# One more state pair weighed on VectorE, a left-over token added outside TensorE, and a new order in the first loop

## What was changed

State pair 6 moves from TensorE to VectorE: its two states and the two of pair 7 are weighed by four operations, three of them in place in PSUM. The left-over token's values are read broadcast over their sequence's 32 rows, and VectorE weighs them in as it takes the values' sum out of PSUM; the division by the softmax's sum comes where the result is added to x. The first queries are made in the block ahead of the loop, and the left-over token's keys, which stood there, are made during the loop's first two steps. The order of the lists changes on all engines.

```diff
-BY_DVE = 7
+BY_DVE = (6, 7)
...
+    def dve_weigh(dve, Z, k, i):
+
+        n = 2 * BY_DVE[k] + i
+        w = w_st[:, Z % CB, n:n + 1]
+        dve.wait_ge(S["scan_done"], NST * Z + n + 1)
+        if k == 0 and i == 0:
+            dve.wait_ge(S["y_full"], NPE * (Z + 1))
+        else:
+            dve.wait_ge(S["y_state"], NACC * Z + 2 * k + i)
+        if k == 1 and i == 1:
+            if Z >= CB:
+                dve.wait_ge(S["pj_full"], filled("wo", 2 * (Z // CB - 1) + 1))
+            dve.scalar_tensor_tensor(out=yg[:, Z % CB, :], in0=gV[k][:, i, :], scalar=w, in1=ps_y[:, :],
+                                     op0=ALU.mult, op1=ALU.add).then_inc(S["y_read"], 1)
+        else:
+            dve.scalar_tensor_tensor(out=ps_y[:, :], in0=gV[k][:, i, :], scalar=w, in1=ps_y[:, :],
+                                     op0=ALU.mult, op1=ALU.add).then_inc(S["y_state"], 1)
...
         if A is not None:
-            dve.wait_ge(S["p_ready"], A + 1)
-            if A:
-                dve.wait_ge(S["pT_full"], A)
-            dve.reciprocal(rinv[:, :], rsum[:, :])
-            dve.tensor_scalar(plm[:, :], shifted[:, SHIFT - GB * A:SHIFT - GB * A + P], pr[:, L - 1:L], None,
-                              ALU.mult).then_inc(S["plm_ready"], 1)
...
         if Z is not None:
             dve_scan(dve, Z, 6)
+            dve_weigh(dve, Z, 0, 0)
+            dve_weigh(dve, Z, 0, 1)
             dve_scan(dve, Z, 7)
...
-            dve.tensor_copy(pT[:, :], ps_m[:, 0:3 * P]).then_inc(S["pT_ready"], 1)
+            dve.tensor_copy(pT[:, :], ps_m[:, 0:2 * P]).then_inc(S["pT_ready"], 1)
...
+            dve.scalar_tensor_tensor(out=o_sb[:, :], in0=left_n[A % 2][:, :], scalar=pr[:, L - 1:L], in1=ps_m[:, 0:D],
+                                     op0=ALU.mult, op1=ALU.add).then_inc(S["o_ready"], 1)
...
+            dve.scalar_tensor_tensor(out=xcur[A % 2][:, :], in0=ps_m[:, D:2 * D], scalar=rinv[:, 0:1], in1=xcur[A % 2][:, :],
+                                     op0=ALU.mult, op1=ALU.add).then_inc(S["x_added"], 1)
```

TensorE's list of a step (waits and the bodies of transposes left out):

```diff
         if A is not None:
             pe_scores(pe, A)
-        if C is not None:
-            pe_sums(pe, C)
+            if A == 0:
+                v["left"].products(pe)
+            if A == 1:
+                v["left"].turns(pe)
             pe_keys(pe, A, 0)
-            pe_gram(pe, A, 0)
+            pe_out(pe, sc - 2, 1)
...
-            pe_keys(pe, A, 1)
+            pe_states(pe, J, 0)
+            pe_gram(pe, C, 1)
             pe_project(pe, "delta", J)
-            pe_gram(pe, C, 1)
...
-            pe.transpose(ps_m[:, 2 * P:3 * P], plm[:, :], ident[:, :]).then_inc(S["pT_full"], 1)
+            pe_keys(pe, A, 1)
             pe_project(pe, "x", J)
-            pe_states(pe, Z, 6)
-            pe_keys(pe, A, 2)
...
             pe_gram(pe, C, 2)
             pe_key_sums(pe, C)
-            pe_project(pe, "gate", J)
...
-            pe.matmul(ps_m[:, 0:D], pT[:, 2 * P:3 * P], left_n[:, :], start=False, stop=True,
-                      skip_group_check=True).then_inc(S["pv_full"], 1)
-            pe_gram(pe, C, 3)
-            pe_states(pe, J, 0)
...
+            pe_project(pe, "gate", J)
+            pe_keys(pe, A, 2)
+            pe_gram(pe, C, 3)
...
+            pe_keys(pe, A, 3)
+            pe_out(pe, sc - 2, 0)
             pe_finish(pe, C)
...
-            pe_keys(pe, A, 3)
+            pe_gram(pe, A, 0)
+            pe_sums(pe, C)
```

The new class Left holds the left-over token's key products, roots, transposes and sums, each a short function with the semaphores it had before, that TensorE, ScalarE, GpSimd and VectorE call in steps 0 and 1:

```diff
+    def products(self, pe):
...
+        pe.matmul(self.bank[:, 0:D], self.ones_b[0:3, :], self.kbias[0:3, 0, :], start=True, stop=False)
+        for dc in range(DC):
+            pe.matmul(self.bank[:, 0:D], self.left_T[:, dc, :], self.w_k[:, dc, :], start=False, stop=(dc == DC - 1))
+        for dc in range(DC):
+            last = pe.matmul(self.bank[:, D:2 * D], self.left_T[:, dc, :], self.wv1[:, dc, :], start=(dc == 0), stop=(dc == DC - 1))
+        last.then_inc(self.s_pe, 1)
```

More of the change, by code:

```diff
@@ L33 @@
 BY_POOL = (1, 2, 3, 4, 5)
-BY_DVE = 7
-BY_PE = tuple(q for q in range(NPAIR) if q not in BY_POOL and q != BY_DVE)
+BY_DVE = (6, 7)
+BY_PE = tuple(q for q in range(NPAIR) if q not in BY_POOL and q not in BY_DVE)
 NPE = len(BY_PE)
@@ L38 @@
 NSUM = NADD + 1
+NACC = 2 * len(BY_DVE) - 1
 H = 16
@@ L148, in loop1_tiles @@
     epi = sb("epi", [P, D])
-    left_n = sb("left_n", [P, D])
-    shifted = sb("shifted", [P, 2 * SHIFT + GB])
+    left_n = [sb(f"left_n{i}", [P, D]) for i in range(2)]
     pairmask = sb("pairmask", [P, 2])
@@ L260, in _ @@
             sp.dma_start(w_oT[:, :, :], a["h_woT"]).then_inc(in_w, 16)
[L261 to L264, removed]
         @block.gpsimd
@@ L288, in _ @@
             last.then_inc(s_pe, 1)
[L289 to L300, removed]
+            pe.wait_ge(s_act, 3)
+            pe.wait_ge(S["xT_in"], 16)
+            for ec in range(DC):
+                if ec:
+                    pe.wait_ge(S["pj_act"], ec)
+                for dc in range(DC):
+                    last = pe.matmul(ps_p, m_qk[:, dc, ec * P:(ec + 1) * P], xT[:, dc, :], start=(dc == 0), stop=(dc == DC - 1))
+                last.then_inc(S["pj_full"], 1)
         @block.scalar
@@ L348, in _ @@
             dve.wait_ge(in_cols, 32)
[L349 to L353, removed]
+            link(dve.tensor_scalar(kbias[:, 0, :], hi_b, ident[:, 0:1], None, ALU.mult))
@@ L365, in _ @@
[L365 to L371, removed]
+    v["left"] = Left(locals(), sem("left_steps"))
@@ new lines, with __init__, store, turns @@
+class Left:
+    def __init__(self, own, own_steps):
+        (self.left_T, self.kl, self.kl2, self.kl3, self.kl_n, self.kl_j, self.vl, self.kst, self.ls, self.lr, self.w_k, self.wv1, self.ones_b,
+         self.kbias, self.epi, self.ident, self.roots, self.ks_all, self.a_neg, self.w_st, self.d_vec, self.b_x, self.b_gh, self.db_x, self.c0,
+         self.s_act, self.s_dve, self.s_pe, self.s_pool, self.s_left, self.s_set, self.in_cols, self.in_k, self.vleft) = (own[k] for k in (
+             "left_T kl kl2 kl3 kl_n kl_j vl kst ls lr w_k wv1 ones_b kbias epi ident roots ks_all a_neg w_st d_vec b_x b_gh db_x c0 "
+             "s_act s_dve s_pe s_pool s_left s_set in_cols in_k vleft").split())
+        self.bank, self.turned = own["ps_s"], own["ps_t"]
+        self.s_own = own_steps
+    def store(self, sp, nc):
+        sp.wait_ge(self.s_act, 6)
+        with nc.allow_non_contiguous_dma(reason="the left tokens' values, sixteen at a time"):
+            sp.dma_start(self.vleft.rearrange("h b c d -> b c h d"),
+                         self.vl.rearrange("p (c h d) -> p c h d", c=DC, h=HH)).then_inc(self.s_left, 16)
+        sp.wait_ge(self.s_left, 16)
+    def products(self, pe):
+        pe.wait_ge(self.s_set, 1)
+        pe.wait_ge(self.in_k, 48)
+        pe.wait_ge(self.s_dve, 2)
+        pe.matmul(self.bank[:, 0:D], self.ones_b[0:3, :], self.kbias[0:3, 0, :], start=True, stop=False)
+        for dc in range(DC):
+            pe.matmul(self.bank[:, 0:D], self.left_T[:, dc, :], self.w_k[:, dc, :], start=False, stop=(dc == DC - 1))
+        for dc in range(DC):
+            last = pe.matmul(self.bank[:, D:2 * D], self.left_T[:, dc, :], self.wv1[:, dc, :], start=(dc == 0), stop=(dc == DC - 1))
+        last.then_inc(self.s_pe, 1)
+    def turns(self, pe):
+        pe.wait_ge(self.s_dve, 4)
+        for c in range(DC):
+            last = pe.transpose(self.turned[:, c * P:(c + 1) * P], self.kl_n[:, c * P:(c + 1) * P], self.ident[:, :])
+        last.then_inc(self.s_pe, 1)
+    def squares(self, act):
+        act.wait_ge(self.s_dve, 3)
+        act.activation(self.kl2, self.kl, ACT.Square, accum_out=self.ls[:, 0:1]).then_inc(self.s_act, 1)
+        act.wait_ge(self.s_pool, 1)
+        act.activation(self.kl_j, self.kl3, ACT.Square, accum_out=self.ls[:, 1:2]).then_inc(self.s_act, 1)
+        act.wait_ge(self.s_pe, 2)
+        act.activation(self.vl, self.bank[:, D:2 * D], ACT.Copy).then_inc(self.s_act, 1)
+    def decays(self, act):
+        act.wait_ge(self.in_cols, 32)
+        act.activation(self.a_neg, self.a_neg, ACT.Exp).then_inc(self.s_act, 1)
+    def cubes(self, pool):
+        pool.wait_ge(self.s_set, 1)
+        pool.wait_ge(self.s_act, 4)
+        pool.tensor_tensor(self.kl3, self.kl, self.kl2, ALU.mult).then_inc(self.s_pool, 1)
+        pool.wait_ge(self.s_act, 5)
+        pool.tensor_tensor(self.lr[:, 0:2], self.ls[:, 0:2], self.roots[:, 3:5], ALU.pow).then_inc(self.s_pool, 1)
+    def keys(self, dve):
+        dve.wait_ge(self.s_pe, 2)
+        dve.tensor_tensor(self.kl, self.bank[:, 0:D], self.epi[:, :], ALU.max).then_inc(self.s_dve, 1)
+    def normalised(self, dve):
+        dve.wait_ge(self.s_pool, 2)
+        dve.tensor_tensor(self.lr[:, 2:3], self.lr[:, 0:1], self.lr[:, 1:2], ALU.mult).then_inc(self.s_own, 1)
+        dve.wait_ge(self.s_own, 1)
+        dve.tensor_scalar(self.kl_n, self.kl3, self.lr[:, 2:3], None, ALU.mult).then_inc(self.s_dve, 1)
+    def sums(self, dve):
+        dve.wait_ge(self.s_pe, 3)
```

(167 more changed lines are left out.)

254 lines of the change are left out of this document (88 added, 166 removed).

## What the kernel has to compute

```python
x = x + cross_attention(ctx_1024, layernorm(x))     # softmax over 257 context tokens
h = layernorm(x)
gate = sigmoid(h @ W_gate.T + b_gate)
x_proj, delta = split(h @ W_in.T + b_in); delta = relu(delta)
# 512 channels, 16 states each, 32 time steps per sequence
state = state * exp(A * delta) + (x_proj * delta) * B
y = state @ C[0] + x_proj * D_vec
x = x + (gate * y) @ W_out.T + b_out
...
k = focused_feature_map(ctx_1024 @ Wk + bk)         # relu, cube, norms
kv = einsum('bhjc,bhjd->bhcd', k, ctx_1024 @ Wv); k.sum(axis=tokens)
```

## Baseline

| what | before |
|---|---|
| median of 3 runs | 1888.05 us (1888.03 to 1888.73) |
| profiled execution, its own time | 1889.07 us |
| its span | 1887.3 us |
| TensorE (PE) busy | 1716.5 us, 91% |
| VectorE (DVE) busy | 1519.5 us, 81% |
| ScalarE (ACT) busy | 1500.6 us, 80% |
| GpSimd (POOL) busy | 1199.8 us, 64% |

### Profiler output for the unedited kernel

One profiled execution on the slowest core, in us unless ns is written; L12 is line 12 of the kernel. 1 busy time (PEld: TensorE's weight loads), 2 busy tenths in 40 slices (PEclk: granted clock), 3 DMA queues, 4 the chain that ended last, 5 costly groups with the idle time before them and its releaser, 6 DMA issues. The chain is left out here.

```text
span 1887.3 us, 41978 instructions
## 1 busy us (share of the span) xinstructions
PE 1716.5 (91%) x14224; PEld 1174.3 (62%) x14255; DVE 1519.5 (81%) x2781; ACT 1500.6 (80%) x3463; POOL 1199.8 (64%) x1365
## 2 busy tenths in 40 slices
PE   3999999999999999999999885568999999999974
PEld 2666656666666666666666541446777777777752
DVE  3438998998998988989989998836788888888853
ACT  2559998988988998989989987324778888888864
POOL 0445765766766766667657745237777887887852
PEclk8999999999999999999999996769999999999976
DMA  6421212213113122131121220000000000000000
GB/s 186 144 96 59 96 49 71 96 48 96 71 48 118 48 77 90 49 108 58 54 101 48 70 91 18 12 12 10 13 15 14 17 14 14 17 14 14 14 8 12
DMA packets 48371, 103.20 MB, mean 55 GB/s; under 512 B 6384, under 2 KB 25072, under 8 KB 43376
## 3 DMA queue, kind: packets, MB, share of 16 engines
q1 hardware_dynamic: 48240, 101.57, 16.3%
HBM read 93.03 MB, written 8.52 MB: 54 GB/s over the span
## 5 line engine op out<-in xcount | busy, mean ns | idle before, releaser
L701 ACT ACTIVATE abuf<-delta,cols 128x496 f32<-128x496 f32 x512 | 333.3, 704 | 46.8 <-DVE yac L957 42.1
L872 POOL TENSOR_TENSOR yac<-yac,gP 128x1024 f32<-128x1024 f32 x128 | 301.8, 2358 | 92.8 <-ACT gP L710 91.4
L957 DVE TENSOR_TENSOR_SCAN gP<-abuf,ps_s 128x512 f32<-128x512 f32 x256 | 295.9, 1198 | 0.6 <-POOL yac L872 0.6
L518 PE MATMUL ps_kv<-w_k,cT 128*128 128x256 f32 x1024 | 255.2, 392 | 0.0
L530 PE MATMUL ps_kv<-kcube,cx 128*128 128x256 f32 x1024 | 242.0, 379 | 0.0
L530 PEld LDWEIGHTS ps_kv<-kcube,cx 128*128 128x128 f32 x1024 | 194.5, 190 | 40.0 <-issue 14.9
L518 PEld LDWEIGHTS ps_kv<-w_k,cT 128*128 128x128 f32 x1024 | 184.0, 189 | 48.9 <-issue 29.0
L590 PE MATMUL ps_kv<-hT,w_pT 128*128 128x512 f32 x384 | 191.7, 623 | 24.8 <-ACT delta L785 16.5
L862 POOL TENSOR_TENSOR kcube<-kcube,ksq 128x512 f32<-128x512 f32 x128 | 166.0, 1297 | 68.4 <-ACT ksq L723 68.4
L710 ACT ACTIVATE gP<-gP,cols 128x512 f32<-128x512 f32 x256 | 169.6, 713 | 0.0
L957 DVE TENSOR_TENSOR_SCAN gL<-abuf,ps_s 128x512 f32<-128x512 f32 x128 | 148.4, 1198 | 6.1 <-ACT abuf L701 5.8
(11 more groups left out here) (324 smaller groups left out, 4177.9 us busy)
## 6 DMA issues: line engine op xcount, KB each, us to landing
cT<-in_h_ctxT SPq DMA_DIRECT2D x32, 1028.0 KB, 7.0
cx<-in_ctx SPq DMA_DIRECT2D x32, 1024.0 KB, 5.6
xT<-in_h_xT SPq DMA_DIRECT2D x8, 512.0 KB, 4.1
xcur<-in_x SPq DMA_DIRECT2D x32, 128.0 KB, 2.0
x_mid<-xb SPq DMA_DIRECT2D x16, 256.0 KB, 3.9
x_c<-x_mid SPq DMA_DIRECT2D x32, 128.0 KB, 2.0
out<-y SPq DMA_DIRECT2D x32, 128.0 KB, 1.7
kv_all<-vleft SPq DMA_DIRECT2D x8, 256.0 KB, 11.0
```

The lines of the kernel that those rows point to most:

```text
L518: last = pe.matmul(bank[:, j * D:(j + 1) * D], cT[G % 2][:, b, dc, j * P:(j + 1) * P], w_k[:, dc, :], start=False, stop=(dc == DC - 1), sk ...
L701: act.activation(abuf[q % 2][:, i, :].rearrange("p (b t) -> p b t", t=T)[:, :, 1:T], delta[J % 2][:, :].rearrange("p (b t) -> p b t", t=T) ...
L872: pool.tensor_tensor(yac[:, :, :], yac[:, :, :], pool_home(q)[:, :, :], ALU.add).then_inc(S["pacc_done"], 1)
L957: dve.tensor_tensor_scan(dst[:, i, :], abuf[q % 2][:, i, :], ps_u[:, :], 0.0, ALU.mult, ALU.add).then_inc(S["scan_done"], 1)
```

## Forecast, written ahead of the run

The prediction took TensorE to set the first loop's pace, busy 398.42 of 400 us. From 1888 us it took 36 for the steps and 13 for the start, added 1 for the last steps: 1840 us, range 1812 to 1868.

## On the chip

Run time went down by 2.6%.

| what | before | after |
|---|---|---|
| median | 1888.2 us (1888.03 to 1888.73, 4 runs) | 1839.33 us (1838.16 to 1841.54, 4 runs) |
| ratio, with its 95% interval | | 0.9742 [0.9725, 0.9759] |
| span of the profiled execution | 1887.3 us | 1839.7 us |

The account below looks back on a forecast made before the run.

Parts of the forecast that it names:

- The pair's share of a step: First loop, steady steps: taking one state pair's weighted sum off TensorE removes 1.8 us a step.
- The gain per step: First loop: a step falls to 32.0 us, a gain of 1.3 us in each of 28 full steps, 36 us.
- the removed work: First loop, TensorE: pair's sum, left-over token's product and a short transpose go, about 2.3 us a step.
- the reserve for waiting: First loop: TensorE's work falls to 31.0 us a step, but waiting between engines makes the step 32.0 us.
- Its reason for the waiting: First loop: three equally full engines waiting for each other in fixed order will not reach 31 us a step.
- the forecast's 32.0: First loop: the predicted length of a full step after the change, 32.0 us.
- VectorE "almost level": First loop: VectorE's work stays almost level at 30.0 us a step, with four PSUM weighings of 747 ns each.
- The start: Before the first loop: the loop begins some 15 us earlier, less 2 us of moved work, a 13 us gain.
- The passage from the last softmax to the second loop: Last steps without keys, bound by VectorE, give back about 1 us.
- The strongest way to be slower: First loop: TensorE waits for VectorE's longer PSUM chain, 4 us a step, giving 1923 us; slower overall had chance 0.10.

## Review

### Why the prediction was right, and where its terms were off

**The main cause.** The time fell because work left TensorE, and nearly all of the net 49 us is the state pair's sum. With that sum alone put back on TensorE the changed kernel took 1888.1 us instead of 1839.3, which is the time before the change. In the old kernel, with its old order and start, cutting the pair's sum and the left-over token's product to 8 columns gave 1839.2 us: four records of a step fell from 592 to 235 ns and two from 431 to 266, 1.8 us by their means, and a full step from 34.04 to 32.45 us, 1.59. The reading behind it was plain in the profile of before: TensorE busy 398.42 of 400 us in the steady stretch, the others 360 and 364.

**The other parts cancel.** In the changed kernel with the pair's sum put back, the stretch up to the sixth softmax was 16.7 us shorter than in the kernel before, and the stretch behind the last one 6.9 us shorter; 26 full steps of 34.91 us, against 34.04, gave 22.5 us back. With the left-over token's product, transpose and mask put back too, so that only the new order and the new start remained, the kernel took 1910.7 us, 22 us more than before. So these are worth 22.6 us in the new order (1910.7 to 1888.1 as they go), but not as work of TensorE alone: put back, the mask on VectorE took 1690 ns, 1.1 us more than in the kernel before, and in every step from 220 to 1000 us it ended 0.08 to 0.10 us behind an addition of GpSimd. What the left-over token's work on TensorE is worth by itself was not measured.

**The pair's share of a step was sized rightly.** The prediction counted 1.8 us a step for the pair's sum on TensorE. Putting it back lengthened a full step from 33.20 to 34.91 us, 1.71 us.

**The gain per step was set too high.** The prediction took 2.3 us off TensorE and kept 1.0 us of that back for waiting: 1.3 us in each of 28 full steps, 36 us. Measured between the sixth and the last softmax, a step fell from 34.04 to 33.20 us, 0.84 us, and 21.9 us in 26 steps. As the profile books it, TensorE's busy time fell by 1.8 us a step, from 33.9 (398.42 / 400 x 34.04) to 32.1 us (386.92 / 400 x 33.20), and its idle time rose by 0.95. So it was the removed work that was set too high, and the reserve for waiting had about the right size. The old order with TensorE's relief alone reached 32.45 us.

**Its reason for the waiting was not the one that cost most.** It said that three equally full engines keep each other waiting. With VectorE's two new weighings cut from 742 to 211 ns the kernel took 1842.2 us, no less than before the cut, so VectorE's load alone did not hold the step; a limit shared by three engines would still allow that. But moving one operation, with no work taken away, gained 26.3 us: what cost most was where one stall stood. In the changed kernel nbias, an operation on one column, runs while GpSimd adds. VectorE's timeline in one step, with the transpose of TensorE that follows (start, duration, idle time before):

```profile
737.54 0.39 DVE L1180 COPY kse<-ps_c 128x256 f32<-128x256 f32 x1
...
737.86 1.98 DVE L1185 SCALAR_TENSOR_TENSOR nbias<-mv,rstd 128x1 f32<-128x1 f32 x1
...
739.75 2.32 DVE L1019 TENSOR_TENSOR_SCAN gP<-abuf,ps_s 128x512 f32<-128x512 f32 x2
...
743.78 0.15 DVE L1061 TENSOR_TENSOR ks_all<-ks_all,ps_m 128x8 f32<-128x8 f32 x1
...
744.08 0.47 PE L683 MATMUL ps_m<-ident,lnh 128*128 128x128 f32 x2 [2.41 <-DVE ks_all L1061]
```

and GpSimd's in the same step:

```profile
736.88 0.60 POOL L963 TENSOR_TENSOR rstd<-ve,nhalf 128x1 f32<-128x1 f32 x1 [2.06 <-DVE ve L1164]
737.46 2.36 POOL L932 TENSOR_TENSOR yac<-yac,gP 128x1024 f32<-128x1024 f32 x1
```

GpSimd's addition ends at 739.82 us and nbias at 739.84. Its input rstd had been ready since 736.88 + 0.60 = 737.48, so it did not wait for data. In every step from 220 to 1000 us it ended 0.01 to 0.03 us behind an operation of GpSimd. The scan, the keys and the key sums stand behind it in the list, and TensorE, with a transpose that needs the key sums' bank, sits idle 2.41 us. Moving nbias behind the next scan pair brought 1813.0 us, 26.3 us less, more than the 14 us by which the steps' term had been overrated. A full step then took 32.30 us, near the forecast's 32.0. The move also brings the next scan pair forward, which was not tried by itself; that VectorE's busy time fell by 1.1 us a step, as much as nbias got shorter, speaks for the stall. Before the change TensorE was idle 1.6 us in 400, so stalls of this kind on VectorE (next part) can have cost little there. The Trainium skill, page "SBUF — State Buffer", section "Who interferes with whom", says that a VectorE instruction with two SBUF inputs contends with a GpSimd instruction that reads SBUF, and that the order of issue decides which of the two is blocked. This trace agrees: 1.98 us for a 128 x 1 operation that ends 0.02 us after GpSimd's addition.

**VectorE "almost level" missed by 0.9 us a step, for a reason of the same kind.** The prediction took the old second weighing's 1616 ns as that operation's price. It read two operands from SBUF, and its times from 751 to 1850 ns show that more than half of it was a stall. The new weighings read one operand from PSUM and take 722 to 757 ns each, about the 747 that were forecast. But nbias took over a stall, 1661 ns where it had 153, and VectorE's busy time rose from 30.7 to 31.6 us a step (360 to 380 us in 400).

**The start was underrated.** 13 us were forecast (15 less 2 for the moved work). The first softmax came 20.3 us earlier, at 23.8 us, and the next five steps, which now hold the left-over token's chain as well, gave back 4.3 us: 16.0 us net.

**Two terms had no place in the sum, or the wrong sign.** The passage from the last softmax to the second loop was 3.6 us shorter, where 1 us of loss was forecast. The second loop, whose code is the same, was 6.1 us shorter. The stretch from 80 to 120 us after its start, before the change (PE, PEld, DVE, ACT, POOL busy, PEclk, DMA share, GB/s):

```profile
1327.00:1367.00 40.00, 37.15 (x497) 28.87 (x497) 28.97 (x77) 29.42 (x60) 28.29 (x51) 0.91 0.05 15
```

and in the changed kernel:

```profile
1286.00:1326.00 40.00, 38.16 (x627) 30.36 (x628) 34.84 (x95) 34.25 (x70) 34.40 (x61) 1.00 0.06 19
```

All engines did more there after the change, at a granted clock of 1.00 against 0.91. What caused this was not tried.

So the forecast of 1840 us met 1839.3 us because its errors cancelled: 14 us too much for the steps, 3 too little for the start, and 4.6 and 6.1 us that were not expected. That it came so near is luck; the direction, and TensorE's work as the cause, were not.

**The strongest way to be slower** was that the new order would make TensorE wait, with 4 us of new waits a step. The waits were real but smaller: 13.1 us of idle time in twelve steps, 1.1 us a step.

### What to carry to other kernels

Where one engine is busy 99% of a stretch, take work off that engine, and price the change by what leaves it; an undo of that one part shows whether the rest of the change helps, and here the rest came to nothing. When its idle time comes back, look for the operation whose mean duration doesn't fit its size: moving a 128 x 1 operation that took 1.7 us gained 26.3 us, and cutting two full weighings gained nothing. A busy share says how much an engine does; what a stall costs depends on who waits for the next result in its list.

### What the runs showed of the hardware that was not expected

A stall for GpSimd is booked as busy time of VectorE's operation, not as idle time, and it wanders with the order. In the kernel before it stood in the weighing of yg, whose 32 instances by source line ranged from 751 to 1850 ns with the same shape, and from 220 to 1000 us ended 0.54 to 0.56 us behind an operation of GpSimd each time:

```profile
L1050 DVE SCALAR_TENSOR_TENSOR yg<-gV,cols,yg x32: 751/1840/1850, 177.6 to 1198.7; 128x512 f32<-128x512 f32 x32
```

An operation need not read two tensors from SBUF to be held: the left-over token's mask reads one tensor and a column of scalars, and it took 268 to 772 ns in the kernel before and 276 to 1758 ns where it was put back in the new order, and in both its end lay 0.07 to 0.10 us behind that of a GpSimd operation in every step from 220 to 1000 us. A weighing that takes one operand from PSUM kept its time while GpSimd added, in the changed kernel's timelines of VectorE and GpSimd:

```profile
822.88 0.75 DVE L1036 SCALAR_TENSOR_TENSOR ps_t<-gV,cols,ps_t 128x512 f32<-128x512 f32 x1
```

```profile
821.79 2.36 POOL L932 TENSOR_TENSOR yac<-yac,gP 128x1024 f32<-128x1024 f32 x1 [1.57 <-ACT gP L771]
```

The second loop, the same code in all kernels, took 545 to 547 us between the first and the last of its products into ps_t in the three kernels that keep the left-over token on TensorE (the one before, the one with TensorE's two products cut, and the one with both put back), and 539 to 540 us in the four that don't. Some 80 to 120 us into it every engine does less in the first three (VectorE 28.9 to 30.5 us of 40, against 34.6 to 34.8); the granted clock there was 0.91 in two of them and 0.96 in the third, 1.00 in the four. Whether the clock fell because the engines had less to do or the other way round, and why it goes with the left-over token, is open.
